# Radial products of the attention edges: 64 rows of the array each, in pairs, with half the weight

**Profile.** The page is one execution under the profiler, slowest core; times in us unless marked ns, Lnnn a source line. Parts: engine busy times, 40 slices in busy tenths (PEclk is TensorE's granted clock), DMA queues, the critical chain, the costliest instruction groups (busy, mean ns, idle before and its releaser), DMA issues. The chain is left out here.

```text
span 6235.4 us, 118391 instructions
## 1 busy us (share of the span) xinstructions
PE 5007.7 (80%) x27459; PEld 3675.1 (59%) x27459; DVE 4649.8 (75%) x14945; ACT 2859.5 (46%) x9291; POOL 4010.3 (64%) x3603
## 2 busy tenths in 40 slices
PE   2776666656999978888779999999999677788886
PEld 1544444433555565555558888888888555555555
DVE  4966666653888849999657877778777577589995
ACT  0021111115899843333347777777777322233332
POOL 0177777774777627777268888878888133277773
PEclk9999999999999979999879999999999766699998
DMA  5133333333555624444323333333333244244444
GB/s 204 35 92 94 97 95 93 92 83 92 131 132 135 122 71 111 112 113 111 70 74 81 83 83 84 85 81 85 84 83 85 53 121 122 79 110 113 111 112 79
DMA packets 561349, 607.37 MB, mean 97 GB/s; under 512 B 250982, under 2 KB 457606, under 8 KB 558966
## 3 DMA queue, kind: packets, MB, share of 16 engines
q0 software_dynamic: 160448, 249.58, 19.5%
q1 hardware_dynamic: 400822, 356.85, 19.0%
HBM read 416.70 MB, written 197.97 MB: 99 GB/s over the span
## 5 line engine op out<-in xcount | busy, mean ns | idle before, releaser
L647 POOL DMA_INDIRECT l_nodes<-table,l_pay x1536 | 1525.9, 993 | 744.7 <-issue 402.3
L735 PE MATMUL pair<-l_msg,l_hot 128*128 128x384 f32 (+1 forms) x3072 | 1202.7, 537 | 190.3 <-DVE l_msg L805 167.1
L671 ACT ACTIVATE l_scaled<-l_nodes,l_pay 128x160 f32<-128x160 f32 x2560 | 858.1, 415 | 910.3 <-DMA l_nodes<-table,l_pay 698.4
L1360 POOL DMA_INDIRECT att_there<-table2s,att_pay x512 | 820.0, 1602 | 285.6 <-issue 174.4
L735 PEld LDWEIGHTS pair<-l_msg,l_hot 128*128 128x128 f32 x3072 | 576.2, 198 | 619.8 <-issue 432.4
L1360 POOL DMA_INDIRECT att_here<-table2d,att_pay x512 | 560.6, 1095 | 156.1 <-issue 155.8
L442 PE MATMUL pair<-now,place_hot_t 26*128 26x128 f32 x1664 | 658.2, 497 | 0.0
L422 ACT ACTIVATE now<-pair 26x128 f32<-26x128 f32 x832 | 222.2, 267 | 889.7 <-PE pair L440 889.7
L523 POOL DMA_INDIRECT sorted_s<-place_pay,sorted_row x416 | 411.6, 990 | 310.8 <-issue 310.8
L523 POOL DMA_INDIRECT sorted_d<-place_pay,sorted_row x416 | 476.1, 1145 | 126.8 <-issue 126.8
L440 PE MATMUL pair<-place_lo,place_hi 128*26 128x128 bf16 x832 | 234.1, 281 | 330.3 <-DVE place_picked L479 272.2
(11 more groups left out here) (342 smaller groups left out, 12378.0 us busy)
## 6 DMA issues: line engine op xcount, KB each, us to landing
krow<-keyrow SPq DMA_DIRECT2D x104, 512.0 KB, 5.1
agg<-l_acc SPq DMA_DIRECT2D x256, 192.0 KB
value<-att_value SPq DMA_DIRECT2D x128, 320.0 KB, 2.5
sum_value<-value SPq DMA_DIRECT2D x128, 320.0 KB
agg<-l_acc SPq DMA_DIRECT2D x128, 240.0 KB
l_nodes<-table,l_pay POOLq DMA_INDIRECT x1536
sorted_s<-fill SPq DMA_DIRECT2D x8, 2208.0 KB
l_pay<-sorted_s SPq DMA_DIRECT2D x128, 138.0 KB
```

Of the source, the lines that this page charges most:

```text
L647: pool.indirect_dma_start(out=nodes[b][:, g, :], out_offset=None, in_=table, in_offset=bass.IndirectOffsetOnAxis(ap=pay[b][:, g, 1:2].bitc ...
L671: act.activation(scaled[j.mod(2)][:, g, i, :], nodes[b][:, g, :], ACT.Copy, scale=y).then_inc(scaled_made, 1)
L735: mm = pe.matmul(sum_ps[j.mod(2)], hot[j.mod(2)][:, g, :], msg[j.mod(2)][:, g, :], start=(g == 0), stop=(g == G - 1))
L1360: pool.indirect_dma_start(out=rows[:, g, :], out_offset=None, in_=table, in_offset=bass.IndirectOffsetOnAxis(ap=pay[j.mod(4)][:, g, at:at ...
```

**Starting point.**

- time, median of 3: 6238.39 us (6224.42 to 6240.1)
- the profiled execution: its time, its span: 6237.28 us, 6235.4 us
- mean granted TensorE clock: 0.940
- busy share of the span: TensorE products, weight loads: 80%, 59%
- VectorE, ScalarE, GpSimd: 75%, 46%, 64%
- radial products (L1461): 3154.5 to 4881.5 us, 1024 records

**Task.**

```python
msg_s = (s_n @ Ws_src)[src] + (s_n @ Ws_dst)[dst]
msg_v = einsum('ncx,cd->ndx', v_n, Wv_src)[src] + einsum('ncx,cd->ndx', v_n, Wv_dst)[dst]
w1 = rbf @ W_rbf                                   # (E, 16) @ (16, 224)
m1_s, m1_v = _cg_tp(msg_s, msg_v, y0, y1, w1[:, :64], w1[:, 64:128], w1[:, 128:160], w1[:, 160:192], w1[:, 192:])
a = (m1_s @ W_alpha).reshape(e, H, AS_)            # logits of the four heads
val_s, val_v = m1_s @ Ws_val, einsum('ecx,cd->edx', m1_v, Wv_val)
val_v = val_v * sigmoid(val_s @ Wg)[..., None]
m2_s, m2_v = _cg_tp(sigmoid(val_s), val_v, y0, y1, w2_ss, ...)
h = concat([m2_s @ Ws_vlin, einsum('ecx,cd->edx', m2_v, Wv_vlin)])   # the value of an edge
# then a softmax of a over the edges of each destination, and the weighted sum of h
```

**Change tried.** The four products of a slot no longer contract all 128 rows of `at_in` each, against a weight that is zero in three quarters of them. Group g = 2h + m contracts the 64 rows of half h, against 64 rows of a weight of 448 columns (224 for each m). They are issued in the order 0, 2, 1, 3, so that neighbours use different halves of the rows. The semaphore is raised twice a slot, and two of its waiters count so (the load of a later slot's records still counts by one).

```diff
@@ attention_edges, tensor engine
-                past(pe, w_made, j - 1)
+                past(pe, w_made, j - 1, 2)
...
-                for g in range(G):
-                    mm = pe.matmul(w_ps[:, g, 0:224], at_in[:, :], wt["rbf"][:, 224 * g:224 * (g + 1)], start=True,
-                                   stop=True, skip_group_check=True)
-                mm.then_inc(w_made, 1)
+                for g in (0, 2, 1, 3):
+                    h, m = g // 2, g % 2
+                    mm = pe.matmul(w_ps[:, g, 0:224], at_in[64 * h:64 * (h + 1), :],
+                                   wt["rbf"][64 * h:64 * (h + 1), 224 * m:224 * (m + 1)], start=True, stop=True,
+                                   skip_group_check=True)
+                    if m == 1:
+                        mm.then_inc(w_made, 1)
@@ attention_edges, vector engine
-                past(dve, w_made, j)
+                past(dve, w_made, j, 2)
@@ WEIGHTS
-    "rbf": (G * WD, G * 224), ...
+    "rbf": (G * WD, 448), ...
@@
+def of_half(w):
+
+    w = w.reshape(G, WD, G, -1)
+    out = np.zeros((G, WD, 2, w.shape[3]), w.dtype)
+    for g in range(G):
+        out[g, :, g % 2] = w[g, :, g]
+    return out.reshape(G * WD, -1)
@@ laid_out
-        "rbf": of_row(g("L2_gnn_W_rbf"), 14), ...
+        "rbf": of_half(of_row(g("L2_gnn_W_rbf"), 14)), ...
```

More of the change, by code:

```diff
@@ L1901 @@
     "skip1": (80, 320), "out1": (128, 483), "skip3": (80, 320), "out3": (128, 483),
-    "rbf": (G * WD, G * 224), "first_s": (96, 160), "first_v": (128, 32), "first_bx": (128, 64), "second_s": (96, 64), "second_v": (128, 32),
+    "rbf": (G * WD, 448), "first_s": (96, 160), "first_v": (128, 32), "first_bx": (128, 64), "second_s": (96, 64), "second_v": (128, 32),
     "two_out": (80, 320), "tab0": (80, 320), "tab1": (80, 320), "tab2": (80, 640), "tab3": (80, 320),
@@ L2112, in laid_out @@
         "out3": sums_out(g("L3_gnn_Wl2_s"), g("L3_gnn_Wl2_v"), g("L3_gnn_Wa")),
-        "rbf": of_row(g("L2_gnn_W_rbf"), 14), "first_s": np.concatenate([g("L2_gnn_W_alpha"), g("L2_gnn_Ws_val")], axis=1),
+        "rbf": of_half(of_row(g("L2_gnn_W_rbf"), 14)), "first_s": np.concatenate([g("L2_gnn_W_alpha"), g("L2_gnn_Ws_val")], axis=1),
         "first_v": g("L2_gnn_Wv_val"), "first_bx": both(g("L2_gnn_Wv_val")[64:]), "second_s": g("L2_gnn_Ws_vlin"), "second_v": g("L2_gnn_Wv_vlin"),
```

**Effect.** Faster: a run takes 0.79% less time than it did.

Against the kernel before, the changed kernel takes 0.9921 of its time (95% interval 0.9899 to 0.9944), 49 us less, or 6189 us beside 6238.39. The prediction was 6150 us in a range of 6128 to 6185; the interval, 6175 to 6203 us, reaches into it. Of nine executions of the changed kernel the three behind this ratio took 6165.21, 6191.0 and 6205.16 us, at mean granted clocks of 0.934, 0.929 and 0.927, and six took 7092 to 7320 us at a mean granted clock of 0.76 to 0.79, which the ratio leaves out and of which there is no trace.

What follows compares the result with a forecast made beforehand. TensorE was taken to pace the attention stage; radial products falling from 1.76 to 1.07 us save about 0.69 us a slot, 88 us over 128 slots, so 6238 becomes 6150 us, range 6128 to 6185.

Steps and rivals of the forecast that it cites:

- TensorE is the pace: Attention stage: TensorE sets the 13.43 us slot; nothing covers the radial products ending its work, so 0.69 us a slot goes.
- the wait behind the products: TensorE, between a slot's radial products and the next transpose: the wait of 0.35 us stays.
- The price of the new form: Radial products on TensorE: edge layers' 0.92 us, scaled by 224/192, gives 1.07 us instead of 1.76.
- The rival, that two products of 224 columns don't run side by side: Radial products stay 1.76 us, changeover adds about 0.1 a slot: 6251 us; within 0.3% had 0.06, slower 0.02.
- VectorE's slack of 2.8 us a slot: Attention stage: VectorE's waiting falls to about 2.1 us a slot and still covers the shorter slot.
- 0.69 us a slot times 128 slots: Attention stage: the whole saving, 88 us, comes off 6238 us, giving 6150.
- half of the gain, 6194 us: Attention stage: smaller gain if the gathers or ScalarE's copies become the pace; no chance of its own given.

Runs made afterwards that it cites:

- the filler: Changed kernel with two small extra products a slot, read by nobody, where TensorE waits for ScalarE's first copy; ratio 0.9924, median 6183.59 us.

**Why the prediction was right about the slot and wrong about the sum.**

The forecast was faster, 6150 us within 6128 to 6185, with 88 us from 0.69 us a slot. It was faster, but by 49 us, 0.9921 of the time before (0.9899 to 0.9944), so 6189 us lies just outside.

The main cause of the gain: TensorE sets the pace of the attention stage, and the four radial products of a slot, two side by side on 64 rows each, take it 1.03 us instead of 1.76. The slot at whole clock went from 13.43 to 12.72 us. With half of the old 128-row products left out of the computation instead, which shortens TensorE's work as much without the new form, the kernel took 0.9861 of the time before (0.9828 to 0.9894), 87 us less: about what the shorter slot is worth.

The main cause of the missing part: TensorE's granted clock. It was whole throughout the steady part of the stage before; in the changed kernel it falls to half for 3.41 us in 23 slots of the profiled execution, each time just as the radial products begin, which gave back 24.8 us. The new form at this place brings the falls. With half of the old products left out there were none at this place, and with the paired products made twice, so that TensorE had its work back, 11 remained. One full 128-row product put between the narrow products and the pairs removed all of them, though its own time kept the kernel at 0.9947 of the time before, and one small 64-row pair put there in the kernel before brought 14 of them to a kernel that had none. Another 8.9 us went at the start of the stage, where the clock came up later; the first six slots cost 10.4 to 43.5 us above whole-clock pace in the traces of all kernels here, so it is not shown that the change did this.

The changeover from 128 to 64 rows itself shows as 0.74 us between the starts of the last narrow group and the first pair, against 0.64 to 0.65 with full rows. The Trainium skill, TensorEngine Tiling (Array Packing), Key Properties, says that changing the tiling mode drains TensorE; the 0.1 us here agree with it. Whether this gap or the 64-row records themselves tip the clock is not shown.

Point by point:

- That TensorE is the pace, and the products' time lies open on its path: right. A slot lost 0.71 us (0.69 forecast). That the two are so near is in part luck: in the median slot the products lost 0.73 us, the changeover added 0.09, which the forecast kept for a rival alone, and the wait behind the products lost 0.07, and the last two nearly cancel.
- The price of the new form, scaled from the edge layers' products of 192 columns to 1.07 us: right, 1.03 measured. The rival, that two products of 224 columns don't run side by side, fell.
- That the wait behind the products stays at 0.35 us: it became 0.28 in the median slot.
- That VectorE's slack of 2.8 us a slot would fall to 2.1 and hold: right, 1.9. Its waits for gathers rose from 1.2 to 25.1 us in 900 and stayed inside that slack.
- That 0.69 us a slot times 128 slots, 88 us, would all reach the end: wrong, and this is the step that failed. The sum took the clock of the stage before for that of the stage after. The durations were priced at whole clock, and nothing was set aside for a change in what the clock does, though the profile before showed the steady part of this stage at whole clock, with TensorE busy for 94% of it, next to stages at 0.62 to 0.96. In the profiled execution the stage gave 53.6 us of the 90.0 that its shorter slots were worth at whole clock, and 24.8 of the missing 36.4 are the falls.
- That half of the gain, 6194 us, would come if the gathers or ScalarE's copies became the pace: near in number by luck. TensorE's waits for the copies fell from 26.6 to 21.1 us in 900, and the gathers' stayed inside VectorE's slack.
- The first idea behind the result, that a slot with less TensorE work lowers the clock, was wrong as well: with half of the old products the slot was as short and the clock whole at this place, and with the paired products made twice the work was back and 11 falls remained. Two small products where TensorE waits for ScalarE left 18, and the kernel took 0.9924 of the time before.

Not settled: what in the new form tips the clock; why the clock comes up later or earlier at the start of the stage; and the single long stretch at half clock in the run with half of the products.

**What to carry to other kernels.**

A change of the array's form can move TensorE's clock as well as its time, as it did here: when products go from full rows to half rows, compare the granted clock of that stage before and after, not only the durations, and look at what stands right ahead of them. Narrow products (here 32 columns) followed by 64-row pairs were the weak place, and wide full-row work exactly there cured it, while filler elsewhere did not; but the cure has its own price, here 0.30 us a slot, 38 us in all, more than the 24.8 that the falls had cost. Price a shorter slot from rows, as here, and widen the range on the side of the smaller gain by what the stage would lose at the lower clock.

**What was not expected of the hardware.**

The clock fell to half while TensorE was busy for 3.38 of the 3.40 us just before; a busy engine in the profile is no sign that the clock will hold. The level goes between 1.0 and 0.5 with nothing in between. The Trainium skill, TensorE: Matmul & The Clock Gate, Part 1, says that the default state is the throttled one and that activity releases it; the trace before agrees in that, of the stages from 2050 us on, the clock is lowest, 0.62, in the one where TensorE is busy least, for 82.7 of 158 us:

```profile
3154.00:4882.00 1728.00, 1611.09 (x12698) 1420.28 (x12698) 1342.32 (x3283) 1233.12 (x4281) 1380.59 (x1024) 0.99 0.32 83
4882.00:5040.00 158.00, 82.74 (x405) 72.44 (x404) 93.68 (x230) 39.46 (x103) 20.46 (x18) 0.62 0.25 72
```

The attention stage shows besides that the form of a few records at one place of a 13 us slot can tip it. A stretch of 3.41 us at half clock cost 1.1 us where paired products fell into it, 1.2 with the filler, and 1.4 us in the kernels with more radial work.
